# Loading each expert tile's W1 by DMA instead of a VectorE copy

## The edit

Four W1 buffers instead of two: two at the old place and two in `x2T`, which the first stage no longer needs. SyncE reads the tile's expert number and starts an SBUF to SBUF DMA of 128 x 516 floats (264 KB). From the fifth load on it waits until SiLU of the tile four back is done. VectorE's copies are gone.

```diff
-        w1t = [gaf[:, i * WW:(i + 1) * WW] for i in range(2)]
+        x2f = x2T[:, :, :].rearrange("p a b -> p (a b)")
+        w1t = [f[:, i * WW:(i + 1) * WW] for f in (gaf, x2f) for i in range(2)]
...
+            def load_w1(j):                                            # SyncE
+                if j >= 4:
+                    sp.wait_ge(hid_ready, j - 3)
+                e = sp.value_load(etile_i[0:1, j:j + 1], min_val=0, max_val=NE - 1)
+                sp.dma_start(w1t[j % 4], W1s[:, bass.ds(e, 1), :].rearrange("p o w -> p (o w)")
+                             ).then_inc(w1t_in[j % 4], 16)
+            sp.wait_ge(tables, 1)
+            sp.wait_ge(w_in, 16 * 2 * NE)
+            sp.wait_ge(ssm_mats, 1)
+            sp.wait_ge(hg_ps, 4 * NG)
+            for j in range(NT):
+                load_w1(j)
...
             def up(j, first=False):                                    # TensorE
                 pe.wait_ge(hTt_ready, j.val + 1)
-                pe.wait_ge(w1t_ready, j.val + 1)
+                pe.wait_ge(w1t_in[j.mod4], 16 * (j.uses4 + 1))
...
-            def copy_w1(j, first=False):                               # VectorE
-                e = dve.value_load(etile_i[0:1, bass.ds(j.val, 1)], min_val=0, max_val=NE - 1)
-                if not first:
-                    dve.wait_ge(pre_ps, j.val - 1)
-                    dve.wait_ge(hid_ready, j.val - 1)
-                V.tensor_copy(w1t[j.mod2][:, :], W1s[:, bass.ds(e, 1), :].rearrange("p o w -> p (o w)")
-                              ).then_inc(w1t_ready, 1)
...
-            copy_w1(Tile(0, 0), True)
             def dve_tile(s, early=0, last=False):
-                if not last:
-                    copy_w1(s + 1, first=early > 1)
```

More of the change, by code:

```diff
@@ L273, in adaln_block @@
         hTt_ps, hTt_ready = sem("hTt_ps"), sem("hTt_ready")
-        w1t_ready = sem("w1t_ready")
+        w1t_in = [sem(f"w1t_in{i}") for i in range(4)]
         pre_ps, hid_ready, y_ps, y_read, outb_ready = (
@@ L684, in silu_tile @@
                     i = nc.scalar.activation(hid[j.mod2][:, k, :], banks[2 + j.mod2][:, k * P:(k + 1) * P], ACT.Silu,
-                                             bias=w1t[j.mod2][:, DH + k:DH + k + 1])
+                                             bias=w1t[j.mod4][:, DH + k:DH + k + 1])
                 i.then_inc(hid_ready, 1)
@@ L886, in up @@
                 for k in range(HC):
-                    i = nc.tensor.matmul(banks[2 + j.mod2][:, k * P:(k + 1) * P], w1t[j.mod2][:, k * P:(k + 1) * P],
+                    i = nc.tensor.matmul(banks[2 + j.mod2][:, k * P:(k + 1) * P], w1t[j.mod4][:, k * P:(k + 1) * P],
                                          hTt[j.mod2][:, :], start=True, stop=True)
@@ L1313, in finish @@
                                 ALU.add).then_inc(outb_ready, 1)
-            dve.wait_ge(w_in, 16 * 2 * NE)
-            dve.wait_ge(b1_in, 16)
-            after()
-            copy_w1(Tile(0, 0), True)
             def dve_tile(s, early=0, last=False):
-                if not last:
-                    copy_w1(s + 1, first=early > 1)
                 if early < 2:
```

## The computation

```python
x = L0_attn_u                                  # (4, 1024, 128) f32
mod = (silu(c) @ wmod).reshape(4, 6, 1, -1)    # sa, ca, ga, sb, cb, gb
h = layernorm(x) * (1 + ca) + sa
x = x + ga * ssm_block(h)                      # diagonal complex scan over 1024 steps, then a layer norm
h = layernorm(x) * (1 + cb) + sb
gate = softmax(h @ Wg + bg)                    # 8 experts, each token goes to the best one
e, w = argmax(gate), max(gate)
x = x + gb * w * (silu(h @ W1[e] + b1[e]) @ W2[e] + b2[e])   # W1: 8 x 128 x 512, W2: 8 x 512 x 128
```

## Where the time went without the edit

| | before |
|---|---|
| median of the runs | 234.86 us |
| profiled execution: its time, its span | 236.26 us, 234.2 us |
| granted TensorE clock over the span (share of full speed) | 0.875 |
| PE, DVE, ACT, POOL busy, share of the span | 71%, 62%, 50%, 59% |
| PE busy, DMA share in 130 to 180 us | 49.53 of 50 us, 0.36 |
| PE busy, DMA share in 180 to 230 us | 41.47 of 50 us, 0.27 |
| queue 1 (transfers issued by SyncE) | 12.77 MB, 21.5% of 16 engines' span |
| queue 0 (gathers, scatters) | 9.79 MB, 15.2% |
| L1300, the VectorE copy of W1 | 39 times, 18.5 us busy |
| chain of waits: DVE, POOL, issue, PE, DMA | 28%, 20%, 16%, 13%, 7% of the span |

### One profiled run, no edit

One profiled execution on the slowest core, in us unless ns is written; L12 is line 12 of the kernel. 1 busy time (PEld: TensorE's weight loads), 2 busy tenths in 40 slices (PEclk: granted clock), 3 DMA queues, 4 the chain that ended last, 5 costly groups with the idle time before them and its releaser, 6 DMA issues.

```text
span 234.2 us, 4182 instructions
## 1 busy us (share of the span) xinstructions
PE 166.2 (71%) x1059; PEld 135.5 (58%) x1060; DVE 145.3 (62%) x450; ACT 117.0 (50%) x392; POOL 138.7 (59%) x140
## 2 busy tenths in 40 slices
PE   0828699668585556370406999999999999989910
PEld 0505286356374345260306899898997888878800
DVE  4698994895999999999920344545443444443310
ACT  2394469844955136342203465656654555446400
POOL 6980265752965533821037477777777777777730
PEclk9999979797999589566555799999999999999985
DMA  4599800000069400506935333433334333333100
GB/s 130 149 310 338 245 1 0 3 0 0 0 134 168 64 0 1 180 0 196 280 80 159 97 103 91 103 109 96 93 88 102 102 101 86 101 103 105 31 2 0
DMA packets 23095, 23.13 MB, mean 99 GB/s; under 512 B 2960, under 2 KB 19526, under 8 KB 23080
## 3 DMA queue, kind: packets, MB, share of 16 engines
q1 hardware_dynamic: 19104, 12.77, 21.5%
q0 software_dynamic: 3744, 9.79, 15.2%
q10 hardware_dynamic: 232, 0.40, 0.5%
HBM read 14.54 MB, written 8.86 MB: 100 GB/s over the span
## 4 chain that ended last, share of the span: by engine, by line
DVE 28%; POOL 20%; issue 16%; PE 13%; DMA 7%; ACT 5%; POOLq 0%; DVEq 0%; ACTq 0%; SPq 0%
POOL out_x L492 6%; POOL hg L487 5%; DVE state L1118 5%; POOL hT L487 5%; PE bank L887 4%; PE bank L903 4%; DMA rows<-pay 3%; DVE st L962 3%; DVE OB L1193 3%; DVE gated L1129 2%; DVE drive L1113 2%; DMA hT<-rows,gidx_i 2%; ACT sq L560 1%; ACT xn L541 1%; DMA hg<-rows,gidx_i 1%
## 5 line engine op out<-in xcount | busy, mean ns | idle before, releaser
L684 ACT ACTIVATE xn<-bank,gated 128x128 f32<-128x128 f32 x156 | 44.5, 368 | 28.3 <-PE bank L887 28.3
L492 POOL DMA_INDIRECT out_x<-gated,sidx_i x39 | 39.9, 1023 | 15.3 <-issue 11.9
L903 PE MATMUL bank<-W2s,xn 128*128 x312 | 46.0, 291 | 0.0
L887 PE MATMUL bank<-gated 128*128 128x128 f32 x312 | 44.1, 286 | 0.0
L903 PEld LDWEIGHTS bank<-W2s,xn 128*128 128x128 f32 x312 | 38.5, 194 | 2.6
L887 PEld LDWEIGHTS bank<-gated 128*128 128x128 f32 x312 | 39.5, 199 | 0.9 <-issue 0.2
L1300 DVE COPY gated<-W1s 128x516 f32 x39 | 18.5, 475 | 33.6 <-PE bank L887 19.8
L487 POOL DMA_INDIRECT hg<-rows,gidx_i x20 | 19.9, 993 | 20.1 <-DMA rows<-pay 14.3
L421 POOL TENSOR_TENSOR tabs<-state,tabs 128x512 f32<-128x512 f32 x8 | 10.4, 1294 | 23.8 <-DVE state L1118 13.1
L677 ACT COPY gated<-bank 128x128 f32<-128x128 f32 x39 | 10.4, 266 | 24.8 <-PE bank L879 24.0
L487 POOL DMA_INDIRECT hT<-rows,gidx_i x19 | 18.9, 993 | 5.8 <-issue 5.2
(11 more groups left out here) (222 smaller groups left out, 309.7 us busy)
## 6 DMA issues: line engine op xcount, KB each, us to landing
rows<-pay SPq DMA_DIRECT2D x4, 1028.0 KB, 6.5
x<-in_L_attn_u SPq DMA_DIRECT2D x4, 512.0 KB, 5.1
W1s<-in_L_ffn_W SPq DMA_DIRECT2D x8, 256.0 KB, 6.2
W2s<-in_L_ffn_W SPq DMA_DIRECT2D x8, 256.0 KB, 6.0
rows<-modb SPq DMA_DIRECT2D x4, 512.0 KB, 10.4
out_x<-gated,sidx_i POOLq DMA_INDIRECT x39, 2.3
wm<-in_L_wmod ACTq DMA_DIRECT2D x1, 384.0 KB, 4.2
hg<-rows,gidx_i POOLq DMA_INDIRECT x20, 3.1
```

The lines of the kernel that those rows point to most:

```text
L492: nc.gpsimd.indirect_dma_start(out_rows, bass.IndirectOffsetOnAxis(ap=sidx_i[:, j:j + 1], axis=0), outb[j % 4], None, bounds_check=NTOK - ...
L684: i = nc.scalar.activation(hid[j.mod2][:, k, :], banks[2 + j.mod2][:, k * P:(k + 1) * P], ACT.Silu, bias=w1t[j.mod2][:, DH + k:DH + k + 1])
L887: i = nc.tensor.matmul(banks[2 + j.mod2][:, k * P:(k + 1) * P], w1t[j.mod2][:, k * P:(k + 1) * P], hTt[j.mod2][:, :], start=True, stop=True)
L903: i = nc.tensor.matmul(banks[6 + j.mod2][:, 0:DM], hid[j.mod2][:, k, :], W2s[:, bass.ds(e, 1), k, :].rearrange("p o d -> p (o d)"), start= ...
```

## Forecast, written ahead of the run

GpSimd was taken to bound the expert tiles, not TensorE or VectorE. 234.9 - 0.5 (shorter GpSimd issues) + 1.2 (0.8 at the start, 0.4 at the end) = 235.6 us, no change, range 232.3 to 241.0.

## Measured

New time over old: 1.0063, so slower.

| | before | after |
|---|---|---|
| median of 20 runs each (lowest to highest) | 234.83 us (233.51 to 236.8) | 236.86 us (234.4 to 238.38) |
| ratio to before, 95% interval | 1 | 1.0063 (1.0032 to 1.0094) |
| profiled execution: its time, its span | 236.26, 234.2 us | 235.68, 233.6 us |
| VectorE busy, share of the span | 62% | 54% |
| PE busy, DMA share in 130 to 180 us | 49.53 of 50 us, 0.36 | 49.95 of 50 us, 0.67 |

The change costs 0.63%, 0.0063 x 234.83 = 1.5 us. The ratio leaves out three executions of the changed kernel that took over 1.5% more than its fastest one; the medians, which lie 2.0 us apart, hold them.

What follows compares the result with a forecast made beforehand.

Steps and rivals of the forecast that it cites:

- What bounds the kernel: Behind the start of the expert tiles: GpSimd sets the time, 2.61 us per scatter and gather, against TensorE's 2.25 us.
- The copies' worth: Tile loop: without 39 VectorE copies GpSimd's issues get a little shorter, 2 us at most over 31 pairs, 0.5 counted.
- The start, +0.8 us: Start of the expert tiles: four loads issued beside the first gather, 3.10 us, may stretch it, adding 0.8 us.
- The end, +0.4 us: End of the chain: the last gather, 3.90 us, may stretch under the added DMA traffic, adding 0.4 us.
- DMA room and load latency: Tile stage: loads take some 41 us of DMA engines, share 0.36 to about 0.7; four buffers let them land in time.

## Looking back

### Why the prediction was right in the main, and where it missed

The prediction was 235.6 us, no change within 1%, range 232.3 to 241.0; measured were 236.86 us and a ratio of 1.0063. It forecast a loss of 0.7 us and half or less of what came: 1.5 us by the ratio, 2.0 by the medians. The main cause of the loss is the four W1 loads that SyncE issues at once, beside GpSimd's first gathers: with the third and fourth of them held back until the second gather had landed, and nothing else altered, the ratio fell to 0.9956 and that gather from 4.20 to 3.08 us.

The figures below come from the two kernels and five variants: no W1 moved after copies for the first four tiles; such copies and then 35 loads; four loads and nothing later; the copies of the kernel before with 39 loads beside them into memory that nobody reads; and the change with two loads held back.

- **What bounds the kernel.** The prediction named GpSimd's issues in the tile loop, 2.60 us for a scatter and a gather, against 2.25 us of TensorE. That held: the pair takes 2.60 us after the change too, and taking 39 copies, 18.5 us of VectorE work, away moved the loop (first scatter to last gather) from 80.29 to 79.59 us only.
- **The copies' worth, 0.5 us counted.** Measured are 0.7 us between two profiles; the loop took 79.5 to 79.7 us in the five kernels without copies in it, 80.29 and 80.95 in the two with them. The size was near by luck, as the reason was another. The prediction compared 0.94 us for the first gathers with 0.97 in the loop and allowed up to some 0.06 us a pair. Without copies the loop's gathers still take 0.97 us. What goes away are a few long issues: seven in the loop of the kernel before took over 1.05 us, one in that of the changed kernel. The longest begin just behind the start of a copy, as in the timeline of the kernel before (VectorE and GpSimd; start us, us):

```profile
171.29 0.98 POOL L487 DMA_INDIRECT hT<-rows,gidx_i  x1 [0.31 <-DVE gated L1312]
171.57 0.43 DVE L1300 COPY gated<-W1s 128x516 f32 x1 [0.64 <-PE bank L887]
...
173.81 0.43 DVE L1300 COPY gated<-W1s 128x516 f32 x1 [0.63 <-PE bank L887]
173.89 1.20 POOL L487 DMA_INDIRECT hT<-rows,gidx_i  x1 [0.30 <-issue]
...
204.83 0.63 DVE L1300 COPY gated<-W1s 128x516 f32 x1 [0.54 <-issue]
```

- The gather at 171.29 was under way when the copy began, and kept its 0.98 us; the one at 173.89 began 0.08 us behind a copy and took 1.20. The copy at 204.83, begun inside a scatter's issue, took 0.63 instead of 0.43 us. The Trainium skill, page "SBUF — State Buffer", section "SBUF: two separate sides", tells of a port pair that VectorE and GpSimd share, held by whichever starts first, so that a copy in VectorE's fast mode keeps GpSimd from writing descriptors. The trace agrees in that issues just behind a copy's start are held up, and the loops price it: some 0.7 us over 31 tiles. It does not agree that whichever comes second always waits: the copy at 171.57 began inside a gather's issue and took its 0.43 us all the same.
- **The start, +0.8 us: the step that was mis-sized.** The prediction saw that the first loads would run beside the gather that starts the chain, but took 0.8 us for it, and called that gather the first; it is the second. In the three kernels with four loads at once it took 4.20, 4.50 and 4.97 us, in the four without 2.98 to 3.12: 1.1 to 1.9 us more than the 3.10 before. From the landing of the last row store to the second transpose it is 6.05 to 6.82 us in the three and 4.8 to 5.0 in the four. DMA work is added there: while the second gather was under way the DMA engines were busy 0.87 of the time with the change, 0.58 before and 0.56 with the third and fourth load held back. The first two loads do no harm by this last kernel, in which they start where they did. The Trainium skill, page "DMA: Bandwidth & Descriptors", section "Queues, rings and completion order", says that each DMA engine serves its queues in turn, a packet each. The trace agrees as far as both sides were slowed: in the kernel with four loads and nothing later the first two loads landed 2.4 us after their issue, the third and fourth, beside the gathers, 3.3 and 5.1 us after theirs. It does not show whether the gather waited for the loads issued ahead of it: the third load, issued at 122.90, had landed at 126.2 when the second gather landed at 128.14.
- **The end, +0.4 us.** The prediction let later loads stretch the last gather, 3.90 us before. It took 4.27 us after; from its issue to the end of the span +0.46 us were measured between the profiles, and 21.0 to 21.3 us in the four kernels with loads in the loop against 20.7 to 20.8 in the three without.
- **DMA room and load latency.** A DMA share (mean busy share of the 16 DMA engines) of about 0.7 in the tile stage was foretold, from 41 us of the engines for the loads; measured were 0.67 in 130 to 180 us and 0.47 in 180 to 230. The loads took less: the share of the queue that SyncE issues on grew from 21.5% to 33.4% of the span, some 28 us. They came in time: TensorE was busy 49.95 of 50 us in 130 to 180 us, so no load held it there, and the waits name none.

What stays open is a part of the size. The terms of the profile pair add up to 1.25 - 0.70 + 0.46 = 1.0 us where the ratio says 1.5, and holding two loads back gained 1.1% (1.0063 / 0.9956), 2.5 us, where the second transpose came 1.2 us sooner behind the store. Another 1.1 us between these two profiles lie from there to the first scatter, 7.68 and 6.57 us, as TensorE's clock rose sooner with the loads held back. Whether the earlier rise comes of the earlier start or is chance, one profile of each kernel does not show: the stretch is 7.68, 7.43 and 6.42 us in the three kernels with four loads at once, and 7.87, 7.03, 6.74 and 6.57 in the others. The intervals are some 0.3 to 0.4% wide to each side. The cost of the 35 later loads is as loose: by the times it is 1.2 us where copies serve the first four tiles, and nothing where loads do (1.0063 with the 35, 1.0067 without).

### What to carry to other kernels

Moving work from an idle engine to the DMA queues is judged by what the transfers lie beside when they start, not by their mean share: here, by the traces, 35 of 39 loads cost about half a microsecond together, and the first four 1.1 to 1.9 us at the one gather beside them. Prefetches that all become ready at the moment a chain begins should be issued in the order in which they are needed, the ones for later tiles behind the first transfers that the chain waits for. Here that turned the change from a loss into a small gain: with two of the four held back the kernel took 0.9956 (0.9921 to 0.9992) of the time before. And when an engine gets lighter that nobody waits for, what is left to gain is what it took from the engine that is the bound, here 0.7 us of 80.

### What the runs showed of the hardware

TensorE's granted clock stood at 0.50 (1.2 GHz) when the tile stage began, and in the kernel before TensorE had run no matmul for the last 7.09 us. It went to 1.00 (2.4 GHz) while TensorE worked without a break, but not at a fixed distance. Slices of the kernel before, and then of the one with copies and loads side by side (us, busy of PE, PEld, DVE, ACT, POOL, then the clock, the DMA share, GB/s):

```profile
131.00:131.50 0.50, 0.50 (x5) 0.50 (x5) 0.00 (x0) 0.00 (x0) 0.00 (x0) 0.79 0.63 114
```

```profile
127.00:127.50 0.50, 0.50 (x4) 0.50 (x4) 0.00 (x0) 0.50 (x3) 0.37 (x1) 0.52 0.69 203
127.50:128.00 0.50, 0.50 (x7) 0.50 (x5) 0.00 (x0) 0.50 (x4) 0.32 (x1) 1.00 0.33 126
```

Taken from these mean clocks, the rise lies near 131.2 us in the first, about 6 us behind the transpose of tile 1 at 125.25, and near 127.5 in the second, 2.8 us behind that transpose at 124.72. The first scatter follows 7.87 us behind the transpose in the one and 6.42 in the other: 1.45 us, as much as the change itself costs. No run here sets apart what moves the rise.
